# Recurrence on eight cores: where the newest write's decayed copy is made, and when the weights are compared

## The edit

The newest write's copy is now made in the step in which the write is made: VectorE multiplies the PSUM bank by the scale and by `rr`, right behind `u`. `rr` is a new GpSimd product for each step, `ru` times the next row of decays. Because VectorE reads the bank once more, TensorE's transpose into it (`next_reads`) now waits for `wn` and stands behind the first `prepare`. The two comparisons move from steps 4 and 6 into the chunk's end, and GpSimd's three operations on the piece into steps 0, 1 and 2 of the next chunk.

```diff
--- before.py
+++ after.py
@@ -554,7 +554,7 @@
     vr = [sb(f"vr{i}", [P, GROUPS, CHUNK, HG]) for i in two]
     gp0 = sb("gp0", [P, pair_at[-1], P])
     cols = sb("cols", [P, 2, 3, P])
-    rows, ru = sb("rows", [P, LEAVES + KEPT, P]), sb("ru", [P, RU, P])
+    rows, ru, rr = sb("rows", [P, LEAVES + KEPT, P]), sb("ru", [P, RU, P]), sb("rr", [P, RU, P])
     kt = [sb(f"kt{i}", [P, LEAVES, P]) for i in two]
     gp = [gp0, sb("gp1", [P, pair_at[-1], P])]
     state = sb("state", [P, H, P])
@@ -588,7 +588,7 @@
     LATE = 5
     BASE = (B6, B6, CT, CT)
     HALVES = (range(0, 2), range(2, 4))
-    sig = signals(sem, "p2_", "decay_in consts kk pk1 pk2 first u ci ct_mm ct_ev gb_mm gm ru wn wold zd z0 scaled_near found_near scaled_far found_far gx_mm gx_ev gc_mm gc_ev ut_mm ut_a ut_v t2_mm ur_a ur_v bs_mm bs_a bs_v bt_mm up_mm st sa dpq pqadd pqd bsq_mm bsq_ev btq_mm pb_ev pb psum out xt_in ones abs sums_mm thr tern al_mm al_ev piece_out wg_in gate_mm gate gate_out", "chunk_in piece_in al_out rows_low rows_high")
+    sig = signals(sem, "p2_", "decay_in consts kk pk1 pk2 first u ci ct_mm ct_ev gb_mm gm ru rr wn wold zd z0 scaled_near found_near scaled_far found_far gx_mm gx_ev gc_mm gc_ev ut_mm ut_a ut_v t2_mm ur_a ur_v bs_mm bs_a bs_v bt_mm up_mm st sa dpq pqadd pqd bsq_mm bsq_ev btq_mm pb_ev pb psum out xt_in ones abs sums_mm thr tern al_mm al_ev piece_out wg_in gate_mm gate gate_out", "chunk_in piece_in al_out rows_low rows_high")
     AHEAD, FIRST = LEAVES - 1, 1
 
     def prepared_in(m):
@@ -1013,10 +1013,11 @@
                             pe.wait_ge(sig["zd"], c)
                     nc.tensor.transpose(nxt, z[:, l + 1].rearrange("p g b x -> p (g b x)"), ident[:, :])
 
-                if more and l >= 1:
-                    next_reads()
                 for ahead in prepared_in(m)[:1]:
                     prepare(ahead)
+                if more and l >= 1:
+                    pe.wait_ge(sig["wn"], (LEAVES - 1) * c + l)
+                    next_reads()
                 if l >= 2 and more:
                     pe.wait_ge(sig["wold"], (LEAVES - 2) * c + l - 1)
                 for r in older[:2]:
@@ -1030,7 +1031,6 @@
                 for r in older[2:]:
                     acc(nxt, pair(c, r, l + 1), wd[(l + 1) % 2][:, r, :])
                 if more and l >= 1:
-                    pe.wait_ge(sig["wn"], (LEAVES - 1) * c + l)
                     acc(nxt, pair(c, l - 1, l + 1), wd[(l + 1) % 2][:, l - 1, :])
                 if l >= 1:
                     extras(c, l)
@@ -1227,8 +1227,12 @@
                     ins = copy(*columns(r, DP[0], r - 3))
                 ins.then_inc(sig["ut_v"], 1)
                 masked(8 * c + 7 + AHEAD)
+                if 0 <= c - TERNARY < 2 * PIECES:
+                    compared(c - TERNARY, 4)
                 dve.wait_ge(sig["t2_mm"], 2 * c + 2)
                 copy(ur[:, 4:8, :], ps[:, DP[1], :].rearrange("p (k i) -> p k i", k=4)).then_inc(sig["ur_v"], 1)
+                if 0 <= c - TERNARY < 2 * PIECES:
+                    compared(c - TERNARY, 6)
                 dve.wait_ge(sig["bs_mm"], 2 * c + 2)
                 copy(bs[:, 2:4, :].rearrange("p q i -> p (q i)"), ps[:, CT, 2 * P:4 * P]).then_inc(sig["bs_v"], 1)
             dve.wait_ge(sig["chunk_in"][n % 2], landed(n))
@@ -1300,11 +1304,6 @@
                 dve.wait_ge(sig["pk1"], m + 1)
                 dve.wait_ge(sig["ct_ev"], m + 1)
                 scaled(first[:, :], pk, m, rows[:, l, :]).then_inc(sig["first"], 1)
-                if l >= 1 and (l < LEAVES - 1 or c + 1 < CHUNKS):
-                    dve.wait_ge(sig["u"], m)
-                    if l in (1, LEAVES // 2):
-                        rows_read(dve, m)
-                    mul(wd[(l + 1) % 2][:, l - 1, :], u[:, l - 1, :], rows[:, by_decay(m), :]).then_inc(sig["wn"], 1)
                 if l == 0 and c >= 1:
                     if c - 1 > 0:
                         dve.wait_ge(sig["zd"], c - 1)
@@ -1323,13 +1322,14 @@
                 dve.wait_ge(sig["pk2"], m + 1)
                 dve.wait_ge(sig["ru"], m + 1)
                 scaled(u[:, l, :], pk, m, ru[:, m % RU, :]).then_inc(sig["u"], 1)
+                if l + 1 < LEAVES - 1 or (l + 1 == LEAVES - 1 and c + 1 < CHUNKS):
+                    dve.wait_ge(sig["rr"], (LEAVES - 1) * c + l + 1)
+                    scaled(wd[l % 2][:, l, :], pk, m, rr[:, (m + 1) % RU, :]).then_inc(sig["wn"], 1)
                 if l == 0 and c >= 1:
                     found(c, 3, LEAVES).then_inc(sig["scaled_far"], 1)
                 if l < LEAVES - 1:
                     for ahead in prepared_in(m):
                         masked(ahead)
-                if 0 <= c - TERNARY < 2 * PIECES and l in (4, 6):
-                    compared(c - TERNARY, l)
                 if has_out(c - 1) and l < LEAVES - LATE:
                     late(c - 1, l + LATE)
                 if has_out(c) and l >= 3:
@@ -1351,6 +1351,9 @@
             if s % (LEAVES // 2) == 0:
                 rows_read(pool, m)
             pool.wait_ge(sig["ct_ev"], m + 1)
+            if s >= 1 and (s < LEAVES - 1 or m + 1 < STEPS):
+                pool.wait_ge(sig["ru"], m)
+                mul(rr[:, m % RU, :], ru[:, (m - 1) % RU, :], rows[:, by_decay(m), :]).then_inc(sig["rr"], 1)
             mul(ru[:, m % RU, :], rows[:, s, :], rows[:, by_decay(m), :]).then_inc(sig["ru"], 1)
 
         def outputs(c, r):
@@ -1359,16 +1362,17 @@
             x = pq[:, :, LEAF * r:]
             mul(x, x, leaf_decay(al, 8 * c + r, width[r])).then_inc(sig["pqd"], 1)
 
-        def ternary(k):
+        def ternary(k, step):
 
             w = piece[k % 4][:, :]
             up, down = tern[0][:, :], tern[1][:, :]
-            pool.wait_ge(sig["tern"], 5 * k + 2)
-            nc.gpsimd.tensor_tensor(up, up, down, ALU.subtract).then_inc(sig["tern"], 1)
-            pool.wait_ge(sig["tern"], 5 * k + 3)
-            nc.gpsimd.tensor_tensor(up, up, w, ALU.subtract).then_inc(sig["tern"], 1)
-            pool.wait_ge(sig["tern"], 5 * k + 4)
-            nc.gpsimd.tensor_tensor(w, w, up, ALU.add).then_inc(sig["tern"], 1)
+            pool.wait_ge(sig["tern"], 5 * k + 2 + step)
+            if step == 0:
+                nc.gpsimd.tensor_tensor(up, up, down, ALU.subtract).then_inc(sig["tern"], 1)
+            elif step == 1:
+                nc.gpsimd.tensor_tensor(up, up, w, ALU.subtract).then_inc(sig["tern"], 1)
+            else:
+                nc.gpsimd.tensor_tensor(w, w, up, ALU.add).then_inc(sig["tern"], 1)
 
         for m in range(FIRST):
             writes_to(m)
@@ -1420,8 +1424,8 @@
                     nc.gpsimd.tensor_scalar(thr[:, 1, :], thr[:, 0, :], 1e-8, 0.5, ALU.add, ALU.mult).then_inc(sig["thr"], 1)
                     pool.wait_ge(sig["thr"], 2)
                     nc.gpsimd.tensor_scalar(thr[:, 2, :], thr[:, 1, :], -1.0, None, ALU.mult).then_inc(sig["thr"], 1)
-                if 0 <= c - TERNARY < 2 * PIECES and l == LEAVES - 1:
-                    ternary(c - TERNARY)
+                if 0 <= c - 1 - TERNARY < 2 * PIECES and l < 3:
+                    ternary(c - 1 - TERNARY, l)
             if has_out(c):
                 pool.wait_ge(sig["pb_ev"], o + 1)
                 for q, by in enumerate(decays(c, 0, LEAVES)):
```

## What the kernel has to compute

```python
def step(St, inp):                       # 512 tokens, 16 heads, state 128x128
    kt, qt, vt, at, bt = inp
    Sk = jnp.einsum('bhij,bhj->bhi', St, kt)
    err = Sk - vt
    Sn = at[..., None] * St - (bt[..., None] * err)[..., None] * kt[:, :, None, :]
    ot = jnp.einsum('bhij,bhj->bhi', Sn, qt)
    return (Sn, ot)

def ternary_quant(W):
    scale = jnp.mean(jnp.abs(W))
    q = jnp.clip(jnp.round(W / (scale + 1e-08)), -1.0, 1.0) * scale
    return W + jax.lax.stop_gradient(q - W)
```

## Baseline

| what | before |
|---|---|
| median of 3 runs | 706.55 us (705.46 to 717.08) |
| profiled execution | 706.65 us |
| its span, slowest core | 704.9 us |
| TensorE matmuls busy | 613.5 us (87%) |
| VectorE busy | 508.9 us (72%) |
| ScalarE busy | 296.2 us (42%) |
| GpSimd busy | 389.1 us (55%) |
| granted TensorE clock, die medians | 0.973, 0.972 |

### Its profile

The page is one execution under the profiler, slowest core; times in us unless marked ns, Lnnn a source line. Parts: engine busy times, 40 slices in busy tenths (PEclk is TensorE's granted clock), DMA queues, the critical chain, the costliest instruction groups (busy, mean ns, idle before and its releaser), DMA issues.

```text
span 704.9 us, 16518 instructions; the slowest of 8 cores (691.5 to 704.9 us)
## 1 busy us (share of the span) xinstructions
PE 613.5 (87%) x5982; PEld 441.8 (63%) x5982; DVE 508.9 (72%) x1298; ACT 296.2 (42%) x905; POOL 389.1 (55%) x478
## 2 busy tenths in 40 slices
PE   5979797779998999999999998889998799899964
PEld 2444343656776776776777766767675566678653
DVE  2698987955756778577686786877869778745594
ACT  2886684736554433534344334333333332230101
POOL 7083845654355586776866857756474827550000
PEclk9999999969999999999999999999999999999986
DMA  8149867485234641634525314224040400160000
GB/s 256 36 117 305 220 233 232 166 260 140 88 96 175 210 138 75 225 99 159 196 84 173 110 74 177 89 94 154 14 155 12 148 20 17 61 270 1 0 0 8
DMA packets 50484, 89.64 MB, mean 127 GB/s; under 512 B 3922, under 2 KB 32083, under 8 KB 48100
## 3 DMA queue, kind: packets, MB, share of 16 engines
q1 hardware_dynamic: 50404, 88.58, 38.2%
HBM read 63.40 MB, written 24.84 MB: 125 GB/s over the span
## 4 chain that ended last, share of the span: by engine, by line
PE 53%; DVE 23%; issue 11%; POOL 6%; ACT 3%; DMA 2%; SPq 1%; POOLq 0%; DVEq 0%; ACTq 0%
PE ps L812 17%; DVE p_y L295 7%; PE ps L208 6%; PE ps L807 5%; DVE p_gp L1177 5%; PE ps L854 4%; PE ps L796 2%; PE ps L818 2%; PE ps L836 2%; PE ps L877 2%; DVE p_top L1727 2%; DVE p_zw L1733 2%; PE ps L823 2%; DVE keep_al L326 1%; PE ps L860 1%
## 5 line engine op out<-in xcount | busy, mean ns | idle before, releaser
L1344 POOL TENSOR_TENSOR p_wd<-p_wd,p_rows 128x128 f32<-128x128 f32 (+2 forms) x95 | 107.3, 1130 | 90.7 <-DVE p_wd L1177 88.0
L208 PE MATMUL ps<-p_xT,p_w 128*128 128x512 f32 (+1 forms) x256 | 98.2, 536 | 18.0 <-DVE p_y L295 9.5
L812 PE MATMUL ps<-p_wd,p_gp 128*128 128x128 f32 x672 | 112.7, 289 | 0.0
L1177 DVE TENSOR_TENSOR p_gp<-ps,keep_mn 128x256 f32<-128x256 f32 x224 | 101.8, 490 | 3.9 <-PE ps L807 3.9
L1050 ACT ACTIVATE p_rows<-ps 128x128 f32<-128x128 f32 (+1 forms) x128 | 39.4, 308 | 150.0 <-PE ps L796 149.4
L812 PEld LDWEIGHTS ps<-p_wd,p_gp 128*128 128x128 f32 x672 | 89.9, 193 | 14.5 <-issue 10.0
L295 DVE SCALAR_TENSOR_TENSOR p_y<-ps,p_cw,p_y 128x511 f32<-128x511 f32 (+2 forms) x144 | 78.7, 604 | 22.8 <-ACT p_y L238 22.5
L208 PEld LDWEIGHTS ps<-p_xT,p_w 128*128 128x128 f32 x256 | 46.9, 196 | 70.2 <-issue 55.2
L1181 DVE SCALAR_TENSOR_TENSOR p_u<-ps,keep_sc,p_ru 128x128 f32<-128x128 f32 x128 | 44.7, 349 | 49.2 <-PE ps L812 44.3
L1344 POOL TENSOR_TENSOR p_state<-p_state,p_decay 128x512 f32<-128x512 f32 x56 | 71.9, 1285 | 0.0
L1181 DVE SCALAR_TENSOR_TENSOR p_first<-ps,keep_sc,p_rows 128x128 f32<-128x128 f32 x128 | 45.5, 355 | 30.5 <-PE ps L812 23.8
(11 more groups left out here) (198 smaller groups left out, 1242.4 us busy)
## 6 DMA issues: line engine op xcount, KB each, us to landing
p_decay<-scratch_ac SPq DMA_DIRECT2D x14, 1024.0 KB, 5.2
p_w<-wpack SPq DMA_DIRECT2D x16, 512.0 KB, 11.6
p_ia<-scratch_ia SPq DMA_DIRECT2D x14, 512.0 KB, 3.7
p_ke<-scratch_ke SPq DMA_DIRECT2D x14, 512.0 KB, 4.9
p_rows<-scratch_al SPq DMA_DIRECT2D x104, 64.0 KB
scratch_ia<-p_ia SPq DMA_DIRECT2D x2, 2048.0 KB, 9.8
scratch_ke<-p_ke SPq DMA_DIRECT2D x2, 2048.0 KB, 10.8
scratch_ia<-p_ia SPq DMA_DIRECT2D x2, 1792.0 KB, 7.1
```

Source lines behind the costliest of these rows:

```text
L208: mm = nc.tensor.matmul(ps[:, u % BANKS, 0:n], w[hg % 2][:, what, k, hh, :], xT[:, k, lo:S], start=(k == 0), stop=(k == KT - 1))
L812: return nc.tensor.matmul(out, lhsT, rhs, start=False, stop=True, skip_group_check=True)
L1177: mul = lambda o, a, b: nc.vector.tensor_tensor(o, a, b, ALU.mult)
L1344: mul = lambda o, a, b: nc.gpsimd.tensor_tensor(o, a, b, ALU.mult)
```

## Timing with the edit

Run time went up by 2.1%.

| what | before | after |
|---|---|---|
| median | 706.0 us (4 runs, 704.15 to 717.08) | 719.95 us (4 runs, 718.3 to 721.95) |
| ratio after to before | | 1.0214, 95% interval 1.0183 to 1.0246 |
| span of the profiled execution, slowest core | 704.9 us | 718.2 us |
| GpSimd busy | 389.1 us (55%) | 431.4 us (60%) |
| VectorE busy | 508.9 us (72%) | 501.0 us (70%) |

What follows compares the result with a forecast made beforehand. Inside a chunk TensorE was taken to set the pace, in a ring with VectorE. 9.8 us more for later masking, less 1.6 us for the comparisons, gave 8.2 us, or about 714 us, range 702 to 724.

Steps and rivals of the forecast that it cites:

- within 2%: Whole kernel: the time after the change stays within 2% of the time before; chance 0.72.
- main term: Steps 1 and 3 of a chunk: masking ends about 0.35 us later; 2 steps x 14 chunks, 9.8 us more.
- the removed work: VectorE between `first` and `u`: the newest write's copy, 0.319 us, leaves a stretch mostly spent waiting for TensorE.
- the added work: VectorE directly behind `u`: a product of 0.350 us ahead of the masking that TensorE's later products wait for.
- In the other steps ... I expect nothing: Steps other than 1 and 3: TensorE has chunk products to do before it needs the masking, so no loss.
- its way to a clearly slower time: Last chunks: five more steps in each of four pay 0.35 us (7 us), comparisons overrun (4 us); about 725 us.
- GpSimd's additional product ... should fit in its idle time: GpSimd in each step: one more product of about 0.5 us, expected to fit in its idle time.
- The credit of 1.6 us for the comparisons: Eight chunks with comparisons in their steps: moving these to the chunk's end gains 0.2 us a chunk.

## Looking back

### Why the prediction had the sign and missed the size

Measured were 719.95 us against 706.0 us, ratio 1.0214 (1.0183 to 1.0246). The forecast was 714 us, a loss of 8.2 us; the loss was 14 us. The time lies inside the range of 702 to 724 us, but beyond the middle of it, and the interval holds 2%, so "within 2%", to which the prediction gave 0.72, is neither borne out nor refuted. That the forecast came as near as it did is in part luck: its main term was too large, and the stages that lost most were not in its sum.

The main cause is the new place of the newest write's copy: directly behind `u` (the write itself) on VectorE, ahead of the masking that TensorE's next products wait for. With this copy and GpSimd's product for it alone, and the weights' work where it was, the kernel took 718.78 us against 705.93 us (ratio 1.0162, 1.0101 to 1.0224). Without GpSimd's product (the copy then lacks its decay) it still took 716.01 us against 705.92 us (ratio 1.0156, 1.012 to 1.0193). With the moves of the weights' work alone it took 702.6 us against 705.93 us (0.9945, 0.9909 to 0.998).

The times do not single out this cause. With GpSimd's product alone, read by nobody, the kernel took 717.74 us (ratio 1.0172), and with TensorE's new order alone 716.28 us (ratio 1.017). These two still have the old copy, and in their profiled executions it stalled for 4.7 to 5.4 us on four and on three of the eight cores, the slowest ones among them. The lengths of the recurrence's chunks (16 stretches of 32 tokens) do single it out. They are medians of eight cores, summed over all chunks but chunk 2, which can wait for a load. The copy with its product cost 11.5 us, the copy without the product 8.8 us, the product alone 5.0 us, TensorE's order alone 1.4 us; the whole change cost 12.5 us.

Point by point (a chunk has 8 steps, counted from 0):

- The prediction said that the removed work had been hidden and the added work stands ahead of what TensorE waits for. That held. In steps 1 and 3 of a chunk TensorE's products for a later step started 0.26 us later behind `u`, and the steps became 0.21 us longer each, both with and without GpSimd's product. They were unchanged with the product alone and with TensorE's order alone.
- The term of the sum, 2 steps x 14 chunks x 0.35 us = 9.8 us, was mis-sized. A step lost 0.21 us and not 0.35 us, since the instruction behind the copy starts 0.26 us after it and TensorE takes a little of that in; 28 such steps make 5.9 us. And chunks 1 and 3 to 10 together lost only 3.0 us with the copy alone, because in chunks 8 to 10 steps 4 and 6 gave it all back (in chunk 9 they became 0.14 and 0.41 us shorter).
- "In the other steps ... I expect nothing" is the step that failed most. The four chunks before the last one, with outputs or their masked products, lost 6.0 us with the copy alone, the last one 1.4 us, the first chunk 1.1 us. There TensorE waits for VectorE: in step 2 of the chunk before the last its wait for `first`, the other value that VectorE makes in a step, grew from 0.85 to 1.47 us (median of eight cores). The prediction had this only as its way to a clearly slower time, with 7 us.
- A part of that loss was a mechanism that the prediction did not have. The earlier copy lets GpSimd start its decays earlier, beside VectorE's sums and scalings of outputs, whose inputs are both in SBUF: one scaling took 0.37 to 0.38 us where GpSimd did not run and 0.61 us where it ran during more than half of it.
- "GpSimd's additional product ... should fit in its idle time" failed. In the first chunk VectorE stood 1.86 us at the copy until the product was there. The product alone, read by nobody, made the chunks 5.0 us longer; with the copy in its new place it added 2.7 us. With the three operations on a weight piece, GpSimd had 7.0 us more to do in a chunk in which it had waited 4.3 us.
- The credit of 1.6 us for the comparisons was too small by itself and too large in company. The moves alone gained 3.9 us by the ratio. On top of the copy they gained nothing: 719.95 us with them, 718.78 us without, each measured against its own runs of before. GpSimd's operations then held up its decayed copies in the chunks 8 to 10, which went from 27.59 us to 28.61 us each. With these operations put back at the chunk's end the kernel took 721.36 us: chunks 8 to 10 gained 1.0 us each, chunks 4 to 7 lost 0.7 us each.

Not settled is how the loss of the copy without GpSimd's product divides between its place on VectorE, TensorE's order that goes with it, and the earlier start of GpSimd's decays; no run separated them. The traces bound the last one in part: in the four chunks before the last one, which lost 4.6 us there, VectorE's sums and scalings of outputs took 1.2 us longer in all.

### What to carry to other kernels

An instruction that fills an engine's wait can cost nothing where it stands, as the old copy did here; before moving it, find what stands behind its new place and in which stages that engine is the one the others wait for, and sum those stages apart from the rest. Idle time of a helper engine is a budget for the whole change: two moves that each fit may not fit together, as the weights' moves showed (3.9 us gained alone, nothing with the copy). And a helper that is freed to start earlier may run beside instructions that it slows (0.38 us to 0.61 us for one scaling here). Where the slowest core of eight sets the time, single stalls can hide what a change does; the lengths of the stages over all cores showed it.

### What the runs showed of the hardware

VectorE's products of two SBUF inputs can be held up for as long as GpSimd works back to back. It is rare: before, one of 888 old copies on the eight cores took over 2 us, and 24 took over 1 us. This one stood at the end of a chunk (timeline):

```profile
557.06 4.69 DVE L1177 TENSOR_TENSOR p_wd<-p_u,p_rows 128x128 f32<-128x128 f32 x1
...
558.85 1.27 POOL L1344 TENSOR_TENSOR p_state<-p_state,p_decay 128x512 f32<-128x512 f32 x1
560.07 1.53 POOL L1344 TENSOR_TENSOR p_pb<-p_pb,keep_dd 128x128 f32<-128x128 f32 x4
561.67 0.34 DVE L1181 SCALAR_TENSOR_TENSOR p_u<-ps,keep_sc,p_ru 128x128 f32<-128x128 f32 x1
```

The product lasts 4.69 us and ends at 561.75 us, 0.15 us after GpSimd's run (561.60 us). TensorE, idle meanwhile, came back at half its clock (columns: stretch, busy us of each engine, granted clock, DMA):

```profile
558.00:561.00 3.00, 0.55 (x5) 0.25 (x2) 3.00 (x1) 0.62 (x3) 3.00 (x6) 0.93 0.01 3
561.00:564.00 3.00, 1.61 (x13) 1.28 (x17) 2.00 (x7) 0.25 (x2) 1.11 (x3) 0.50 0.93 344
564.00:567.00 3.00, 3.00 (x32) 2.25 (x28) 0.93 (x5) 0.80 (x3) 0.00 (x0) 0.50 0.28 96
```

The granted clock fell to 0.50, the lower of its two levels (1.2 GHz), and that step took 13.68 us, where in the next chunk it took 8.22 us. Minimum, median and maximum in ns of the old copy (that core) and of the copy from PSUM (a core of the kernel with the copy alone):

```profile
L1177 DVE TENSOR_TENSOR p_wd<-p_u,p_rows x111: 270/284/4687, 150.7 to 626.7; 128x128 f32<-128x128 f32 x111
```

```profile
L1181 DVE SCALAR_TENSOR_TENSOR p_wd<-ps,keep_sc,p_rr x111: 339/342/350, 153.1 to 635.1; 128x128 f32<-128x128 f32 x111
```

The copy from PSUM is slower at the median (342 ns against 284 ns) and was never held up: in the profiled executions of the four kernels that have it, it took at most 0.352 us on any core. No chunk of any core there is longer than 40 us save the first. In those of the kernels with the old copy, stalls of 4.6 to 5.4 us stood on one core of before, one with the moves alone, three with TensorE's order alone and four with the product alone.

The Trainium skill, in "SBUF — State Buffer", section "Who interferes with whom", says that a VectorE instruction with two SBUF inputs contends with a GpSimd instruction that reads SBUF, and one with at most one SBUF input, outside VectorE's 2-port modes, does not. The traces agree: 4.69 us for the one at its longest, at most 0.352 us for the other. The same page of the Trainium skill, section "SBUF: two separate sides", has the lock held for one whole instruction; here the copy, begun at 557.06 us, ended only behind seven GpSimd instructions that started after it (557.86 to 561.60 us), so for a run of back-to-back instructions the measurement decides.
